# Biases as a 128-row matmul operand, and P·V with the high and low parts of V side by side

**Profile.** The page is one execution under the profiler, slowest core; times in us unless marked ns, Lnnn a source line. Parts: engine busy times, 40 slices in busy tenths (PEclk is TensorE's granted clock), DMA queues, the critical chain, the costliest instruction groups (busy, mean ns, idle before and its releaser), DMA issues.

```text
span 2389.3 us, 51109 instructions
## 1 busy us (share of the span) xinstructions
PE 2227.3 (93%) x15030; PEld 2064.0 (86%) x15030; DVE 1698.1 (71%) x5479; ACT 1473.6 (62%) x4831; POOL 397.7 (17%) x620
## 2 busy tenths in 40 slices
PE   5899999999999999999999999999999999999985
PEld 5788888988888988888988888988888988888985
DVE  4577777777777777777777777777777777777673
ACT  4566755666755666755666755666755666755562
POOL 0010121110121110121110121110121110121111
PEclk8899999999999999999999999999999999999998
DMA  5112222112222111222111222111222112222110
GB/s 164 45 38 48 64 64 57 43 43 49 64 64 57 43 44 47 64 64 57 42 45 47 64 64 57 44 42 48 64 64 57 43 43 48 64 64 57 34 31 14
DMA packets 132681, 128.43 MB, mean 54 GB/s; under 512 B 22052, under 2 KB 132648, under 8 KB 132648
## 3 DMA queue, kind: packets, MB, share of 16 engines
q1 hardware_dynamic: 132648, 128.03, 21.6%
HBM read 39.86 MB, written 12.58 MB: 22 GB/s over the span
## 4 chain that ended last, share of the span: by engine, by line
PE 84%; DVE 8%; issue 3%; ACT 2%; SPq 1%; DMA 1%; POOL 0%; DVEq 0%; POOLq 0%; ACTq 0%
PE bank L428 10%; PE bank L443 9%; PE bank L438 8%; PE bank L439 8%; PE bank L430 8%; PE bank L429 8%; PE bank L540 6%; PE bank L561 5%; PE bank L557 4%; PE bank L558 4%; PE bank L447 4%; PE bank L525 4%; PE bank L600 2%; DVE stat_b L998 1%; PE bank L651 1%
## 5 line engine op out<-in xcount | busy, mean ns | idle before, releaser
L724 ACT ACTIVATE prob<-prob,nmax 128x256 f32<-128x256 f32 x768 | 382.5, 504 | 0.0
L735 ACT ACTIVATE qk_part<-bank 128x512 fp32r<-128x512 f32 x384 | 207.9, 593 | 225.2 <-PE bank L540 137.2
L719 ACT ACTIVATE junk<-prob 128x256 bf16<-128x256 f32 x768 | 312.1, 414 | 1.3 <-DVE nmax L897 1.3
L1082 POOL TENSOR_TENSOR ex<-ex,adjT 128x256 f32<-128x256 f32 x128 | 91.6, 738 | 1323.0 <-ACT ex L797 1323.0
L897 DVE CUSTOM_DVE_ANT_0 prob<-bank,adj_in 128x256 f32<-128x256 f32 x768 | 279.1, 420 | 44.3 <-PE bank L525 31.7
L920 DVE TENSOR_TENSOR qk_part<-bank,qk_part 128x512 fp32r<-128x512 f32 x384 | 245.4, 680 | 84.5 <-ACT qk_part L735 84.2
L438 PE MATMUL bank<-h_hi,w_hi 128*128 128x256 f32 x1152 | 290.4, 281 | 1.8 <-ACT h_hi L775 1.4
L439 PE MATMUL bank<-h_hi,w_lo 128*128 128x256 f32 x1152 | 289.9, 281 | 0.0
L540 PE MATMUL bank<-ident,prob 128*128 128x128 f32 x1536 | 214.8, 283 | 70.2 <-DVE qk_part L920 69.9
L698 ACT ACTIVATE qk_part<-bank 128x512 fp32r<-128x512 f32 x96 | 57.4, 598 | 332.4 <-DMA stack<-qk_part 228.0
L540 PEld LDWEIGHTS bank<-ident,prob 128*128 128x128 f32 x1536 | 180.2, 145 | 87.4 <-issue 84.0
(11 more groups left out here) (136 smaller groups left out, 5889.5 us busy)
## 6 DMA issues: line engine op xcount, KB each, us to landing
stack<-qk_part SPq DMA_DIRECT2D x1152, 64.0 KB, 2.0
xin<-in_x_dram SPq DMA_DIRECT2D x32, 384.0 KB, 3.9
x<-in_x_dram SPq DMA_DIRECT2D x32, 384.0 KB, 3.1
out_dram<-cz SPq DMA_DIRECT2D x32, 384.0 KB, 2.4
adj_in<-in_adj_dram SPq DMA_DIRECT2D x32, 256.0 KB, 2.7
prob<-in_L_gnn_Wq_dram SPq DMA_DIRECT2D x3, 192.0 KB, 2.6
prob<-in_L_gnn_Wk_dram SPq DMA_DIRECT2D x3, 192.0 KB, 3.9
prob<-in_L_gnn_Wv_dram SPq DMA_DIRECT2D x3, 192.0 KB, 4.5
```

The costliest lines, as they stand in the source:

```text
L719: act.activation(junk[:, n, :], prob[:, g % 2, h % 2, n, :], ACT.Abs, accum_out=asum[:, h, n:n + 1]).then_inc(s_abs, 1)
L724: act.activation(p, p, ACT.Exp, bias=nmax[:, h, n:n + 1], scale=-1.0, accum_out=esum[:, h, n:n + 1]).then_inc(s_exp, 1)
```

**Timings so far.**

| | before |
|---|---|
| device time, median of 3 | 2389.32 us (2389.29 to 2391.68) |
| the profiled execution: time / span | 2390.98 us / 2389.3 us |
| TensorE matmul busy | 2227.3 us, 93% |
| VectorE busy | 1698.1 us, 71% |
| ScalarE busy | 1473.6 us, 62% |
| GpSimd busy | 397.7 us, 17% |
| chain that ended last | TensorE 84%, VectorE 8%, issue 3%, ScalarE 2% |
| mean granted TensorE clock | 0.975 of full |

**Task.**

```python
# A: heads of 32; adj is added twice
q, k = x @ Wq.T, x @ Wk.T
v = x @ Wv.T + bv
p = softmax(q_h @ k_h.T * 384**-0.5 + 2 * adj)      # per head; rows whose scores are all zero give zero
x1 = layernorm(x + concat(p @ v_h) @ Wo.T + bo)
# B, l = 0, 1 (h starts as x1)
u = h @ (h @ W_left[l].T).T / sqrt(384)              # lower part and diagonal; W_right above it
e = exp(u) * adj
h_lin = h @ W_lin[l].T + b_lin[l]
h = relu(layernorm_ab(e / (sum(e) + 1e-10) @ h_lin))
out = layernorm(x1 + h)
```

**Modification.**

1. A bias is now one matmul over all 128 rows. `bias_row` holds the high part of bias n in row 32n and the low part in row 32n+1, and zeros elsewhere; column n of `bias_of` is one in rows 32n to 32n+31 and zero elsewhere, and is the stationary operand, repeated 128 times by a zero step.
2. `v_both` holds for a pair of heads [hi0, 0, lo0, 0, hi1, 0, lo1], 32 columns each. One matmul on a 128-column window gives the product with the high part in output rows 0 to 63 and with the low part in rows 64 to 127. A head needs 4 matmuls instead of 6 (the product of low by low comes with them). The two pairs of a chunk have a half of `ov_bank` each.
3. The two halves must then be added and moved: ScalarE copies rows 64 to 127 of both pairs into `heads_lo` (2 instructions), VectorE adds rows 0 to 63 (2 instructions) into `heads`, ScalarE copies that to `xo_hi` and GpSimd subtracts for `xo_lo` (new step H).
4. V is copied and split in one instruction per 128 tokens on each engine instead of two.
5. The orders of TensorE, ScalarE, VectorE and GpSimd are laid out anew; some steps change places, with the set otherwise the same.

```diff
@@ matmul operands
             def bias(o, n, start):
-                return pe.matmul(o, stack[SR:SR + 2, 1, 0, 0:P],
-                                 stack[SR:SR + 2, 0, 2 * n:2 * n + 2, :].rearrange("p a b -> p (a b)")[:, 0:H],
-                                 start=start, stop=False)
+                return pe.matmul(o, bias_of[:, n:n + 1].to_broadcast([P, P]), bias_row[:, :], start=start, stop=False)
...
+                        o = ov_bank[:, g % 2 * N:(g % 2 + 1) * N]
                         for i in range(2):
-                            j = 2 * (g % 2) + i
-                            sl = slice(SLOT[j], SLOT[j] + P)
                             pe.wait_ge(pt_hi_s, at(ta, HEADS, 2 * g + i + 1))
                             for kt in range(NT):
-                                rh = pt_hi[:, 2 * i + kt, :]
-                                pe.matmul(ov_bank[:, 0:N], v_hi[:, kt, c, sl], rh, start=j == 0 and kt == 0, stop=False)
-                                pe.matmul(ov_bank[:, 0:N], v_lo[:, kt, c, sl], rh, start=False, stop=False)
+                                pe.matmul(o, v_pair(kt, g, i), pt_hi[:, 2 * i + kt, :], start=i == 0 and kt == 0,
+                                          stop=False)
                             pe.wait_ge(pt_lo_s, at(ta, HEADS, 2 * g + i + 1))
                             for kt in range(NT):
-                                mm = pe.matmul(ov_bank[:, 0:N], v_hi[:, kt, c, sl], pt_lo[:, 2 * i + kt, :],
-                                               start=False, stop=j == PER - 1 and kt == NT - 1)
+                                mm = pe.matmul(o, v_pair(kt, g, i), pt_lo[:, 2 * i + kt, :], start=False,
+                                               stop=i == 1 and kt == NT - 1)
@@ ScalarE, step PV of an odd pair, and the new step H
-                        act.activation(xo_hi[:, c, :], ov_bank[:, 0:N], ACT.Copy).then_inc(ot_hi, 1)
+                        for k in range(2):
+                            ins = act.activation(heads_lo[k * 2 * HD:(k + 1) * 2 * HD, :],
+                                                 ov_bank[2 * HD:P, k * N:(k + 1) * N], ACT.Copy)
+                        ins.then_inc(ot_part, 1)
+                    if name == "H":
...
+                        act.wait_ge(ot_sum, at(ta, HC, c + 1))
+                        act.activation(xo_hi[:, c, :], heads[:, :], ACT.Copy).then_inc(ot_hi, 1)
@@ VectorE, the same step
-                        dve.wait_ge(ot_hi, at(ta, HC, c + 1))
-                        dve.tensor_tensor(xo_lo[:, c, :], ov_bank[:, 0:N], r32(xo_hi[:, c, :]),
-                                          ALU.subtract).then_inc(ot_lo, 1)
+                        dve.wait_ge(ot_part, at(ta, HC, c + 1))
...
+                        for k in range(2):
+                            rows = slice(k * 2 * HD, (k + 1) * 2 * HD)
+                            ins = dve.tensor_tensor(heads[rows, :], ov_bank[0:2 * HD, k * N:(k + 1) * N],
+                                                    heads_lo[rows, :], ALU.add)
+                        ins.then_inc(ot_sum, 1)
@@ GpSimd, new step H
+                        pool.wait_ge(ot_hi, at(ta, HC, c + 1))
+                        pool.tensor_tensor(xo_lo[:, c, :], heads[:, :], r32(xo_hi[:, c, :]),
+                                           ALU.subtract).then_inc(ot_lo, 1)
@@ ORDERS, the last steps of each engine in a turn (TensorE: first stretch too)
-  pe:   ("V",), ("u", 0), ("S", 2), ("lin", 0), ("T", 0), ("ctx", 0), ("T", 1), ("PV", 0), ("S", 3), ("ht", 1), ("PV", 1),
+  pe:   ("V",), ("u", 0), ("lin", 0), ("S", 2), ("T", 0), ("ctx", 0), ("PV", 0), ("T", 1), ("ht", 1), ("S", 3), ("PV", 1),
-  pe:   ("PV", 3), ("T", 4), ("u", 1), ("PV", 4), ("T", 5), ("PV", 5), ("O",), ("ctx", 1), ("AT",),
+  pe:   ("T", 4), ("PV", 3), ("u", 1), ("PV", 4), ("T", 5), ("PV", 5), ("O",), ("ctx", 1), ("AT",),
-  act:  ("T", 4), ("T", 5), ("u", 1), ("PV", 5), ("e", 1), ("AT",),
+  act:  ("H", 0), ("PV", 3), ("T", 4), ("H", 1), ("T", 5), ("PV", 5), ("u", 1), ("H", 2), ("e", 1), ("AT",),
-  dve:  ("N", 5), ("u", 1), ("T", 5), ("PV", 5), ("e", 1), ("O",), ("ctx", 1), ("LN",),
+  dve:  ("N", 5), ("T", 5), ("u", 1), ("PV", 5), ("e", 1), ("O",), ("ctx", 1), ("LN",),
-  pool: ("e", 0), ("ctx", 0), ("keep",), ("e", 1), ("O",), ("ctx", 1), ("AT",),
+  pool: ("e", 0), ("ctx", 0), ("H", 0), ("keep",), ("H", 1), ("e", 1), ("H", 2), ("O",), ("AT",), ("ctx", 1),
```

More of the change, by code:

```diff
@@ L39, in adj_resnorm_kernel @@
     BV, BO, BL = 0, 1, 2
-    VAL = [0, 128, 224, 352]
-    SLOT = [VAL[j] - HD * j for j in range(PER)]
-    VW = VAL[-1] + HD
+    VW = 7 * HD
+    HEAD_AT = 3 * HD
     SLICES = len(MATS) * HC
@@ L78, in adj_resnorm_kernel @@
         SR = 3 * HD
-        v_hi = sb("v_hi", [P, NT, HC, VW], F32R)
-        v_lo = sb("v_lo", [P, NT, HC, VW], F32R)
+        bias_row = sb("bias_row", [P, H], F32R)
+        bias_of = sb("bias_of", [P, len(BIAS)], F32R)
+        v_both = sb("v_both", [P, NT, PAIRS, VW], F32R)
+        heads_lo = sb("heads_lo", [P, N])
+        heads = sb("heads", [P, N])
         prob = sb("prob", [P, 2, 2, NT, N])
@@ L156, in adj_resnorm_kernel @@
         s_bias = sem("bias_landed")
+        s_bsel = sem("bias_tiles_made")
         s_bhi = sem("bias_hi")
@@ L188, in adj_resnorm_kernel @@
         pv_used = sem("pv_products_done")
+        ot_part = sem("heads_lo_part_copied")
+        ot_sum = sem("heads_parts_added")
         ot_hi = sem("heads_out_hi_done")
@@ L237, in adj_resnorm_kernel @@
         stored = sem("out_stored")
-        A_STEPS = {"XT", "QK", "V", "S", "N", "T", "PV", "AT", "O", "LN"}
+        A_STEPS = {"H", "XT", "QK", "V", "S", "N", "T", "PV", "AT", "O", "LN"}
         B_STEPS = {"keep", "ht", "m", "lin", "u", "e", "ctx", "z"}
@@ L277, in adj_resnorm_kernel @@
             "pool": [
-                ("affine",), ("residual",), ("e", 0), ("ctx", 0), ("keep",), ("e", 1), ("O",), ("ctx", 1), ("AT",),
+                ("affine",), ("residual",), ("e", 0), ("ctx", 0), ("H", 0), ("keep",), ("H", 1), ("e", 1),
+                ("H", 2), ("O",), ("AT",), ("ctx", 1),
             ],
@@ L309, in b_bank_free, with v_part, v_src, v_pair @@
                 pe.wait_ge(s, at(tb - 1, per, pl * per // LAYERS + k))
[L311 to L317, removed]
+        def v_part(n, lo):
+            o = 2 * HD * lo
+            return v_both[:, n, :, o:o + 5 * HD].rearrange("p g (j w) -> p g j w", w=HD)[:, :, 0:5:4, :]
+        def v_src(n):
+            return bank[2 + n][:, 0:H].rearrange("p (g j w) -> p g j w", g=PAIRS, w=HD)
+        def v_pair(kt, g, i):
+            return v_both[:, kt, g, HEAD_AT * i:HEAD_AT * i + P]
         def steps(eng, ta, tb, tc):
@@ L381, in _ @@
             sp.wait_ge(s_blo, len(BIAS))
+            sp.wait_ge(s_bsel, 2 + len(BIAS))
             for n in range(len(BIAS)):
-                for part, row in ((bias_hi, SR), (bias_lo, SR + 1)):
-                    sp.dma_start(r32(stack[row:row + 1, 0, 2 * n:2 * n + 2, :].rearrange("p a b -> p (a b)")[:, 0:H]),
-                                 r32(part[n])).then_inc(s_brow, 16)
+                for part, row in ((bias_hi, HD * n), (bias_lo, HD * n + 1)):
+                    sp.dma_start(r32(bias_row[row:row + 1, :]), r32(part[n])).then_inc(s_brow, 16)
             for i in range(EARLY, EARLY + LSTAGE):
@@ L495, in body @@
                         if m == 2 and not first_a:
-                            pe.wait_ge(ot_lo, at(ta - 1, HC, HC))
+                            pe.wait_ge(ot_sum, at(ta - 1, HC, HC))
                         b = bank[2 + m]
@@ L508, in body @@
                             pe.wait_ge(s_brow, 16 * 2 * len(BIAS))
-                            pe.wait_ge(s_zero, 5)
+                            pe.wait_ge(s_zero, 3)
                         for n in range(NT):
@@ L534, in body @@
                             if g == 0:
-                                pe.wait_ge(v_lo_s, at(ta, 2 * NT, 2 * i + 2))
+                                pe.wait_ge(v_lo_s, at(ta, NT, i + 1))
                             else:
@@ L547, in body @@
                             if c > 0:
-                                pe.wait_ge(ot_lo, at(ta, HC, c))
+                                pe.wait_ge(ot_sum, at(ta, HC, c))
                             else:
                                 pe.wait_ge(qk_lo, at(ta, HC, HC))
+                        o = ov_bank[:, g % 2 * N:(g % 2 + 1) * N]
                         for i in range(2):
-                            j = 2 * (g % 2) + i
-                            sl = slice(SLOT[j], SLOT[j] + P)
                             pe.wait_ge(pt_hi_s, at(ta, HEADS, 2 * g + i + 1))
                             for kt in range(NT):
-                                rh = pt_hi[:, 2 * i + kt, :]
-                                pe.matmul(ov_bank[:, 0:N], v_hi[:, kt, c, sl], rh, start=j == 0 and kt == 0, stop=False)
-                                pe.matmul(ov_bank[:, 0:N], v_lo[:, kt, c, sl], rh, start=False, stop=False)
```

(41 more changed lines are left out.)

**Estimate beforehand.** The prediction took TensorE, 93% busy, to bound the kernel. It summed 2389 − 204 (biases and PV) + 64 (chain before O) + 10 (waits elsewhere, net) = 2259 us, and predicted 2258 us, 2200 to 2315 us in 8 cases of 10.

**Effect.** The kernel now needs 2.5% more time.

The changed kernel took 2451.1 us, median of 4 runs (2447.5 to 2453.0), against 2390.4 us before: 1.0252 times the time, 95% interval 1.0234 to 1.027. A saving of 131 us was forecast; it lost 61 us.

A forecast was written before the change was run, and what follows sets the result against it.

The forecast's parts named there:

- TensorE bounds the kernel, so matmul time is worth nearly its full length: Whole kernel: matmul time removed from TensorE, 204 us together, is all on the path unless a new wait takes it back.
- Biases: Bias matmuls: a full-height operand runs at the ordinary pace, saving some 0.39 us on each of 256, 100 us.
- PV: Probabilities-times-V matmuls on TensorE: 768 of 2304 go, at 0.135 us each, saving 104 us.
- The chain before O: Last PV to O's last chunk: copies, additions and subtraction make O stand about 2 us a turn, costing 64 us.
- Elsewhere and the new orders: Waits for transposed probabilities grow by up to 1 us a turn; against the new orders' gains, 10 us net cost.
- The rival, softmax and T becoming the pace: ScalarE's and VectorE's chain sets the pace: TensorE stands some 7 us more each turn, about 2410 us; slower: chance 0.06.

**Why the prediction was wrong.**

The main cause of the measured loss is the new orders. Put alone on the kernel before, they took it from 2388.1 to 2452.4 us; the whole change takes 2451.1. The other half, new bias and PV with the old orders, took 2393.5 us, as good as no change, because there the adding of the two halves takes back all that TensorE saves (107 against 102 us). Either cost taken away ends the loss: without the adding, but with the new orders, the kernel took 2365.5 us.

Three moves make most of what the orders cost. ScalarE copied the transposes of heads 0 and 1 (T 0) behind its softmax part for heads 4 and 5 (S 2) instead of ahead of it. VectorE split the last Q/K chunk 2.8 us later in the turn, so the DMAs that read the buffer T 0 is copied into landed at 31.7 us of the turn and not 30.3. And VectorE put the small normalising step z 0 ahead of T 0's low part. TensorE stood 2.90 us before PV 0 and ran behind it at 0.62 of full clock. With the three moves taken back together the changed kernel took 2400.3 us; they were not tried one by one, but for the first, which alone made it slower (2472.2 us).

Point by point:

- **TensorE bounds the kernel, so matmul time is worth nearly its full length: wrong by about a third.** Forecast were 204 us. A kernel with the new operands and the old orders, which leaves the adding out (so that O gets neither the low-part products nor the odd pairs), took 2286.0 us, 102 us less. The matmul time of a turn had fallen by 4.82 us, 154 us in all, and 46 us of it came back as waits (3.10 to 4.54 us a turn). TensorE was 93% busy before, but steps were already close to what feeds them.
- **Biases, 100 us: right in mechanism, a little large.** V, the two lin steps and O became 0.66 to 0.71 us shorter each (O by the kernel without the adding: 4.17 to 3.51 us), 2.7 us a turn, 86 us. The zero-step operand loads at the ordinary 188 ns.
- **PV, 104 us: likewise.** The six PV steps went from 9.91 to 7.15 us a turn, 88 us. The matmuls that are left take a little longer, 0.149 us each against 0.138.
- **The chain before O, 64 us: right place, too small.** The stop in O was 1.8 us a turn, near the 2 us forecast. But the adding cost 86 us with the new orders (2365.5 against 2451.1) and 107 us with the old (2286.0 against 2393.5). Left out was that O then runs in part at half clock, 4.88 us in the mean instead of 3.51, and that the adding of the first chunk also stands on VectorE ahead of what T 3 (the transposes of heads 6 and 7) waits for: the low part of T 2 in the old orders, the normalising of its own heads in the new. Without the adding the wait before T 3 was 0.2 to 0.3 us, with it 1.2 to 1.3. The instructions of the chain took about what was priced: 0.78 us for the two copies, 0.85 for the two additions, 0.42 for the copy, 0.91 for the subtraction, which had been put at 0.72.
- **Elsewhere and the new orders, 10 us net: this is the step that failed most.** It had to hold the 46 us of returning waits above and the orders, which cost 64 us with the old operands, 58 us with the new and 80 us without the adding: 104 us where 10 were forecast. The trace of before held the clue: T 0's copy began only when the last stacking DMA had landed, and T 1 already waited 1.90 us. A diff that moves S 2, the last Q/K split and z 0 around exactly that spot had to be followed step by step, and was passed over as noise.
- **The rival, softmax and T becoming the pace with 2410 us:** the right direction and the right steps, underrated in its chance. TensorE stood 4.5 us more in each turn and not 7 (3.10 to 7.58), but the saving it was set against was smaller too.

The runs add up, taken in one order: 2388 − 102 (less TensorE work) + 107 (adding) + 58 (orders) = 2451 us. In the other order the last two are 80 (orders) and 86 (adding), so how they share the cost is known only to some 20 us. Of the 192 us between forecast and result, matmul time is 50 (154 instead of 204), waits elsewhere with the orders 94 and the adding 43; the rest comes of working in turns of the middle and of rounding.

The clock is a part of what the waits cost. Behind the stop of 2.90 us, and behind the pair of 0.97 and 0.85 us in O, the granted clock showed stretches at 1.2 GHz: in O, ten matmuls of 384 columns in 2.9 us behind the stops, at 0.50, against 0.17 us each before them. The Trainium skill, "TensorE: Matmul & The Clock Gate", section "HAM oscillation — how this bites in real kernels", describes such a pattern: a wait between bursts of matmuls drops TensorE to half rate, and the next burst starts slow. The trace agrees, with shorter stops than the waits for DMA in that section. What the case adds is that the same pair of stops need not do it. In the changed kernel the granted clock behind them was 1.00 in 6 of 24 turns and 0.54 to 0.68 in the others; with the three moves back it was 1.00 in 20 of 24 and 0.54 in four. The traces do not show why, and it stays open.

**What to carry to other kernels.**

A change of an order list is a change of its own and should be timed alone: here it cost as much as the whole change (64 us alone, 61 us the whole), while the clever operands with their adding came out at zero (2393.5 us). Before TensorE work is taken out of a kernel that already waits once a turn, ask at each wait what will end it, and whether that comes any earlier; and count the stages between the last product of a step and its first reader, as two more engines in that path can cost all that the matmuls saved. A producer's copy (here T 0) should not stand behind a long piece of other work that it could precede, but moving it alone can make things worse (2472.2 us) when a second wait holds the same reader.

**What the runs showed of the hardware that was not expected.**

- How the idle time is cut went with the clock here, and not its sum alone. In the changed kernel, with 7.58 us of waits a turn, one of them 2.90 us long, the matmuls of a turn took 65.81 us. With the three moves taken back there were 7.31 us of waits, none over 1.4 us in the mean of the turns, and the matmuls took 64.36 us, the granted clock in the middle of the run being 0.97 and 1.00.
- The same stops were followed by a low clock in some turns and not in others. In the changed kernel the granted clock behind the two stops in O repeats every four turns (0.66, 0.54, 0.63, 1.00), though the stops are the same 0.97 and 0.85 us each time. With the new operands in the old orders, where the stops are 0.97 and 0.19 us, it was 1.00 in all of 24 turns.
- A matmul whose stationary operand is one column repeated by a zero step loads it in the ordinary time: 188 ns, the median of 256 loads.
